# A transformer block on eight cores: finer projection slots in attention, loads a stage ahead, shared FFN weight space

## The edit

- Attention: a pair's projection units are spread over 32 slots (steps 1 and 2 of each four) instead of 16 (step 1). The two row sums and the copy of them move from the fourth step to the first step of the next four. The loads of x for the second sequence are issued two tiles earlier, and half of the weight pieces for the mean one step later.
- The output stage's weight and its first block of attention output are loaded during attention, into the space of buffers that are no longer used there. The first 20 of 32 chunks of the first FFN weight are loaded during the output stage, the other 12 at the start of the first FFN stage.
- Both FFN weights share one buffer `wq`: the chunks of the second are loaded over the first's in five parts, each when the second sequence's product has passed it.
- The row extremes of the first sequence are reduced in 8 units of two tiles within two groups, and not one tile per group over the second sequence. Its scales are stored then, and the first block of 512 rows is loaded and quantised in 16 units of 1024 columns during groups 22 to 29 of the first FFN stage.
- The extremes of the second sequence are reduced during the first block of the second FFN stage, in 8 units, and no longer between the stages.

```diff
         total = sum(cost(u[0]) for u in units)
-        at, acc = [[] for _ in range(17)], 0.0
+        at, acc = [[] for _ in range(33)], 0.0
         for u in units:
             at[min(last, int(acc / total * (last + 1)))].append(u)
             acc += cost(u[0])
         if 12 <= pi < NP2 - 1:
-            at[13].append(("n", pi + 1, 0, 0))
-            at[14].append(("b", pi + 1, 0, 0))
+            at[27].append(("n", pi + 1, 0, 0))
+            at[29].append(("b", pi + 1, 0, 0))
         current, owed = None, None
         for i in range(NSTEP):
             key = (pi, i)
             ops, done = [], []
-            if i % 4 == 1:
+            if i % 4 in (1, 2):
                 if i % NKT == 5 and pi * 4 + i // NKT > 0:
                     owed = pi * 4 + i // NKT - 1
-                todo = at[i // 4]
+                e = i // 4 * 2 + i % 4 - 1
+                todo = at[e]
...
             sy.dma_start(k.bvb[:], k.bv.partition_broadcast(128)).then_inc(q["bv_ld"], 16)
+    load_x(sy, k, NT128)
+    load_x(sy, k, NT128 + 1)
     pn = 0
...
             if pi < 4 and i in LN_STEPS:
-                t = NT128 + 4 * pi + LN_STEPS.index(i)
-                load_x(sy, k, t)
+                t = NT128 + 4 * pi + LN_STEPS.index(i) + 2
+                if t < 2 * NT128:
+                    load_x(sy, k, t)
             while pn < len(PIECES) and PIECES[pn][:2] == (pi, i):
...
+    sy.wait_ge(q["pj_mm"], PLAN.find("v", 3, NKT - 1).fin)
+    load_at(sy, k, 0)
...
+            if pi == 6 and i == 0:
+                g.wait_ge(q["l1_appp"], NT128)
+                g.wait_ge(q["pj_mm"], PLAN.find("t", 2 * NT128 - 1, 1).fin)
+                g.dma_start(k.wo3[:], k.wo).then_inc(q["wo_ld"], 16)
...
         if i % 4 == 3:
             for n in range(4):
                 values(te, k, G - 3 + n)
-            row_sums(te, k, G - 2)
-            row_sums(te, k, G)
+        if i % 4 == 0 and G > 0:
+            row_sums(te, k, G - 3)
+            row_sums(te, k, G - 1)
         for g, m in PLAN.steps[(pi, i)]:
             project(te, k, g, m)
+    row_sums(te, k, NG - 3)
+    row_sums(te, k, NG - 1)
     project(te, k, PLAN.last_spread, 0)
...
-                v.wait_ge(q["l_mm"], (blk + 1) * (NKT // 2))
-                if blk > 0:
-                    v.wait_ge(q["pj_mm"], PLAN.find("s", blk - 1, 0).fin)
-                v.tensor_copy(k.sumb[:], k.psum[:]).then_inc(q["l_cp"], 1)
+            if i % NKT == 0 and blk > 0:
+                copy_sums(v, k, blk - 1)
...
+    copy_sums(v, k, NP2 * 4 - 1)
...
+def copy_sums(v, k, blk):
+    q = k.sem
+    v.wait_ge(q["l_mm"], (blk + 1) * (NKT // 2))
+    if blk > 0:
+        v.wait_ge(q["pj_mm"], PLAN.find("s", blk - 1, 0).fin)
+    v.tensor_copy(k.sumb[:], k.psum[:]).then_inc(q["l_cp"], 1)
...
+def load_at(sy, k, t):
+    s, ti = divmod(t, NT128)
+    sy.dma_start(k.at4[t // 4 % 2][:].rearrange("p (c n) -> p c n", n=512),
+                 k.att_sp[s][:, :, ti * 128:ti * 128 + 512].rearrange("c p n -> p c n")
+                 ).then_inc(k.sem["at_ld"][t // 4 % 2], 16)
...
-                sy.dma_start(k.at4[t // 4 % 2][:].rearrange("p (c n) -> p c n", n=512),
-                             k.att_sp[s][:, :, ti * 128:ti * 128 + 512].rearrange("c p n -> p c n")
-                             ).then_inc(q["at_ld"][t // 4 % 2], 16)
+                if t > 0:
+                    load_at(sy, k, t)
...
-    g.dma_start(k.wo3[:], k.wo).then_inc(q["wo_ld"], 16)
+    for n in range(3):
+        load_wq(g, k, 0, n)
...
+        if G == NG1 + 4:
+            store_s2(sy, k, 0)
+            sy.wait_ge(q["h_mm"], NG1 * 2 * NT512)
+            for i in range(4):
+                sy.wait_ge(q["hs_st"][i], 16 * HC // 4)
+            load_ring(sy, k, 0)
...
+def store_s2(sy, k, s):
+    q = k.sem
+    sy.wait_ge(q["s2_ok"], s + 1)
+    sy.dma_start(k.s2_sp[s].rearrange("(t p) -> p t", p=128),
+                 k.s2s[:, s * NT128:(s + 1) * NT128],
+                 allow_slow_non_contiguous=True).then_inc(q["s2_st"], 16)
+FIRST = 6
+PARTS = (0, 4, 10, 20, 26, HC)
+def load_wq(g, k, w, n):
+    c0, c1 = PARTS[n:n + 2]
+    p0 = (c0 + FIRST) % HC
+    g.dma_start(k.wq[:, p0 * H:(p0 + c1 - c0) * H].rearrange("p (c n) -> p c n", n=H),
+                k.wf_sp[w][c0:c1].rearrange("c p n -> p c n")
+                ).then_inc(k.sem[("w1_ld", "w2_ld")[w]][n], 16)
 def pool_ffn1(g, k):
+    q = k.sem
+    load_wq(g, k, 0, 3)
+    load_wq(g, k, 0, 4)
+    for n in range(5):
+        if n == 2:
+            g.wait_ge(q["s2_st"], 16)
+            g.dma_start(k.s2c[:], k.s2_sp[0][0:512].partition_broadcast(128)
+                        ).then_inc(q["s2c_ld"], 16)
+        G = NG1 + (PARTS[n + 1] - 1) // 2
+        g.wait_ge(q["h_mm"], (G + 1) * 2 * NT512)
+        load_wq(g, k, 1, n)
...
-        if NG1 + 1 <= G < NSEQ * NG1 + 1:
-            tensor_amax(te, k, 0, G - NG1 - 1)
-    for ti in range(NT128):
-        tensor_amax(te, k, 1, ti)
+            if NG1 + 2 <= G < NG1 + 4:
+                tensor_amax(te, k, 0, (G - NG1 - 2) * NT512 + j)
...
-        if s == 0 and j == 0 and c in WPARTS:
-            te.wait_ge(q["w1_ld"][WPARTS.index(c)], 16)
+        if s == 0 and j == 0 and c in PARTS:
+            te.wait_ge(q["w1_ld"][PARTS.index(c)], 16)
...
+        place = (c + FIRST) % HC * H
...
-            mm = te.matmul(k.pwx[n % 3][:], k.w1q[:, c * H + kc * 128:c * H + (kc + 1) * 128],
+            mm = te.matmul(k.pwx[n % 3][:], k.wq[:, place + kc * 128:place + (kc + 1) * 128],
...
+    q = k.sem
+    n = s * NT128 // 2 + b
+    for base, buf in ((0, k.macc[s]), (256, k.mincc[s])):
+        for i in range(2):
+            ti = 2 * b + i
+            mm = te.matmul(k.pam[:, base + i * 128:base + (i + 1) * 128],
+                           buf[:, ti * 128:(ti + 1) * 128], k.ident[:], start=True, stop=True)
+    mm.then_inc(q["am_tp"], 1)
...
-        if NG1 + 2 <= G:
-            vector_amax(v, k, 0, G - NG1 - 2)
+            if NG1 + 2 <= G < NG1 + 4:
+                vector_amax(v, k, 0, (G - NG1 - 2) * NT512 + j)
+            if NG1 + 6 <= G < NG1 + 14:
+                u = (G - NG1 - 6) * 2 + j // 2
+                if j % 2 == 0:
+                    first_qmul(v, k, u)
+                else:
+                    first_qsub(v, k, u)
+        if G == NG1 + 3:
+            vector_scale2(v, k, o, 0)
...
-    vector_amax(v, k, 0, NT128 - 1)
-    vector_scale2(v, k, o, 0)
-    for ti in range(NT128):
-        vector_amax(v, k, 1, ti)
-    vector_scale2(v, k, o, 1)
+def first_qmul(v, k, u):
+    q = k.sem
+    if u == 0:
+        v.wait_ge(q["s2c_ld"], 16)
+    else:
+        v.wait_ge(q["qrnd0"], u)
+    if u % 4 == 0:
+        v.wait_ge(q["ring_ld"][u // 4], 16)
+    v.tensor_tensor(k.m1[:].rearrange("p (c n) -> p c n", n=512),
+                    k.xt[0][:, u * 1024:(u + 1) * 1024].rearrange("p (c n) -> p c n", n=512),
+                    k.s2c[:].unsqueeze(1).broadcast_to([128, 2, 512]),
+                    op=OP.mult).then_inc(q["qmul0"], 1)
+def first_qsub(v, k, u):
+    q = k.sem
+    v.wait_ge(q["qrnd0"], u + 1)
+    v.tensor_scalar(k.xt[0][:, u * 1024:(u + 1) * 1024], k.q1[:], -RM, None,
+                    op0=OP.add).then_inc(q["qsub0"], 1)
...
+            if NG1 + 5 <= G < NG1 + 13 and j % 2 == 0:
+                u = (G - NG1 - 5) * 2 + j // 2
+                a.wait_ge(q["qmul0"], u + 1)
+                if u > 0:
+                    a.wait_ge(q["qsub0"], u)
+                a.activation(k.q1[:], k.m1[:], AF.Identity, bias=k.posRM[:, 0:1], scale=1.0
+                             ).then_inc(q["qrnd0"], 1)
...
+            if n == 5:
+                store_s2(sy, k, 1)
...
-            if i == 0 and c % 4 == 0:
-                te.wait_ge(q["qsub"], idx * 8 + c // 4 + 1)
-            if n == 0 and c in WPARTS:
-                te.wait_ge(q["w2_ld"][WPARTS.index(c)], 16)
+            if i == 0 and c % 4 == 0 and idx > 0:
+                te.wait_ge(q["qsub"], (idx - 1) * 8 + c // 4 + 1)
+            if n == 0 and c in PARTS:
+                te.wait_ge(q["w2_ld"][PARTS.index(c)], 16)
+            if n < 4 and c in (8, 24):
+                tensor_amax(te, k, 1, 2 * n + c // 16)
+            place = (c + FIRST) % HC * H
...
-                               k.w2q[:, c * H + hh * 512:c * H + (hh + 1) * 512],
+                               k.wq[:, place + hh * 512:place + (hh + 1) * 512],
...
 def vector_ffn2(v, k, o):
-    for h in range(8):
-        vector_qmul(v, k, 0, h)
-        if h > 0:
-            vector_qsub(v, k, 0, h - 1)
-    vector_qsub(v, k, 0, 7)
...
+        if n < 4:
+            vector_amax(v, k, 1, 2 * n)
+            vector_amax(v, k, 1, 2 * n + 1)
+        if n == 3:
+            vector_scale2(v, k, o, 1)
```

More of the change, by code:

```diff
@@ L130, in pair @@
             units += [(kind, a, b, i) for i in range(size(kind))]
-        last = 15 if pi < 12 else 12
+        last = 31 if pi < 12 else 25
         total = sum(cost(u[0]) for u in units)
-        at, acc = [[] for _ in range(17)], 0.0
```

(86 more changed lines are left out.)

## The program it belongs to

```python
x = x + layernorm(attention(layernorm(x)) @ wo + bo)  # 16 heads of 64, rotary on the last 1024 rows
h = layernorm(x)
h = act_quant(h) @ weight_quant(w1).T                 # first FFN product, 1024 -> 4096
h = silu(depthwise_conv1d(h, conv_w, conv_b))         # 3 taps along the sequence, per channel
h = act_quant(h) @ weight_quant(w2).T                 # second FFN product, 4096 -> 1024
x = x + layernorm(h)
```

## Baseline

| what | value |
| --- | --- |
| time, median of 2 executions | 3071.49 us (2961.98 and 3181.01) |
| the profiled execution: its own time, its span | 2969.97 us, 2968.2 us |
| spans of the cores | 2950.7 to 2968.2 us |
| mean granted TensorE clock of the cores | 0.917 to 0.930 |
| TensorE busy with matmuls | 2399.4 us, 81% of the span |
| ScalarE, VectorE, GpSimd busy | 54%, 51%, 15% |
| median landing of a hidden-activation store (`hs_sp<-hsb`) | 3.4 us |

### One profiled run, no edit

The page is one execution under the profiler, slowest core; times in us unless marked ns, Lnnn a source line. Parts: engine busy times, 40 slices in busy tenths (PEclk is TensorE's granted clock), DMA queues, the critical chain, the costliest instruction groups (busy, mean ns, idle before and its releaser), DMA issues.

```text
span 2968.2 us, 43875 instructions; the slowest of 8 cores (2950.7 to 2968.2 us)
## 1 busy us (share of the span) xinstructions
PE 2399.4 (81%) x14580; PEld 906.0 (31%) x14580; DVE 1525.5 (51%) x2524; ACT 1604.8 (54%) x1661; POOL 440.9 (15%) x389
## 2 busy tenths in 40 slices
PE   3788887888888888887567452999999962999998
PEld 1222222223232332222123120344333320444443
DVE  3466656666655554444257467555555551443441
ACT  2466776888888888887546360222222221433431
POOL 0011110322222222220023120000000000111211
PEclk9778999999999999998788776999999985999999
DMA  4322223444432222310164534111111117444541
GB/s 120 94 77 77 77 84 84 133 118 128 133 98 71 79 69 77 79 52 15 37 187 136 149 100 128 43 61 68 72 57 58 58 58 211 157 142 151 168 136 71
DMA packets 128620, 290.25 MB, mean 98 GB/s; under 512 B 17681, under 2 KB 66833, under 8 KB 127762
## 3 DMA queue, kind: packets, MB, share of 16 engines
q1 hardware_dynamic: 120866, 254.94, 27.2%
q0 software_dynamic: 7536, 32.51, 5.1%
HBM read 210.84 MB, written 92.31 MB: 102 GB/s over the span
## 4 chain that ended last, share of the span: by engine, by line
PE 56%; DVE 12%; ACT 12%; issue 11%; DMA 8%; POOL 1%; ACTq 0%; DVEq 0%; SPq 0%; another core or an unknown queue 0%; POOLq 0%
PE pwx L1202 15%; PE p L1414 15%; ACT ptil L929 8%; PE sc L602 6%; PE pj L560 5%; PE acc L620 5%; PE pj L569 3%; PE pcx L1221 3%; PE psum L634 3%; DMA xa<-x 2%; DVE invr L738 1%; DMA xt<-hs_sp 1%; DVE bnbuf L1050 1%; DMA at<-att_sp 1%; DVE bnbuf L1051 1%
## 5 line engine op out<-in xcount | busy, mean ns | idle before, releaser
L929 ACT ACTIVATE ptil<-sc,negM 128x1024 bf16<-128x1024 f32 x1024 | 1072.9, 1111 | 263.1 <-PE sc L604 259.6
L1202 PE MATMUL pwx<-xt,w1q 128*128 128x512 bf16 x2048 | 474.1, 385 | 65.9 <-DMA w1q<-w1q_sp 23.1
L1414 PE MATMUL p<-w2q,xt 128*128 128x512 bf16 x2048 | 450.2, 383 | 61.9 <-DVE xt L1493 58.4
L602 PE MATMUL sc<-qres,kres 64*128 64x512 bf16 x1024 | 368.1, 396 | 118.7 <-ACT ptil L929 114.9
L1335 ACT ACTIVATE hsb<-pcx,convb_s 128x512 bf16<-128x512 f32 x256 | 161.6, 683 | 394.0 <-PE pcx L1221 394.0
L604 PE MATMUL sc<-qres,kres 64*128 64x512 bf16 x1024 | 373.8, 401 | 0.0
L1286 DVE TENSOR_TENSOR hsc<-pwx,c1f 128x512 bf16<-128x512 f32 x256 | 177.3, 694 | 256.9 <-PE pwx L1202 248.4
L620 PE MATMUL acc<-ptil,vres 128*64 128x512 bf16 x1024 | 290.0, 409 | 12.6 <-DVE accs L850 10.1
L1414 PEld LDWEIGHTS p<-w2q,xt 128*128 128x128 bf16 x2048 | 201.6, 99 | 310.2 <-issue 73.4
L1202 PEld LDWEIGHTS pwx<-xt,w1q 128*128 128x128 bf16 x2048 | 192.3, 99 | 332.4 <-issue 126.0
L622 PE MATMUL acc<-ptil,vres 128*64 128x512 bf16 x1024 | 290.4, 409 | 0.0
(11 more groups left out here) (154 smaller groups left out, 2392.9 us busy)
## 6 DMA issues: line engine op xcount, KB each, us to landing
wst<-w1l SPq DMA_DIRECT2D x64, 512.0 KB, 4.1
wst<-w2l SPq DMA_DIRECT2D x64, 512.0 KB, 4.7
hs_sp<-hsb SPq DMA_DIRECT2D x64, 512.0 KB, 3.4
xt<-hs_sp SPq DMA_DIRECT2D x32, 1024.0 KB, 12.8
xa<-x SPq DMA_DIRECT2D x32, 512.0 KB, 4.7
xrb<-x SPq DMA_DIRECT2D x32, 512.0 KB, 6.6
x_sp<-x2t SPq DMA_DIRECT2D x32, 512.0 KB, 3.1
x2r<-x_sp SPq DMA_DIRECT2D x32, 512.0 KB, 4.4
```

What stands on the lines that cost most here:

```text
L602: te.matmul(sc[:, 0:512], KK[0:64, kt * 128:(kt + 1) * 128], Q[0:64, qc * 512:(qc + 1) * 512], start=True, stop=True, tile_position=(0, 0))
L929: a.activation(k.ptil[G % 6][:], k.sc[G % 2][:], AF.Exp, bias=k.negM[:, pi:pi + 1], scale=1.0).then_inc(q["ex"], 1)
L1202: mm = te.matmul(k.pwx[n % 3][:], k.w1q[:, c * H + kc * 128:c * H + (kc + 1) * 128], k.xt[s][:, kc * T + j * 512:kc * T + (j + 1) * 512], ...
L1414: mm = te.matmul(k.p2[n % 3][:, hh * 512:(hh + 1) * 512], k.xt[idx % 2][:, base:base + 128], k.w2q[:, c * H + hh * 512:c * H + (hh + 1) * ...
```

## A guess before measuring

The prediction took the kernel as a chain of stages, bounded at joints where TensorE stands still, with the exponential as attention's floor. Its terms summed to 147 us from 2962, giving 2815 us, range 2765 to 2875.

## On the chip

The edit saved 4.1% of the run time.

The changed kernel takes 2840.03 us (median of 11 executions; before 2968.08 us, median of 10). The ratio of after to before is 0.9585, 95% interval 0.9569 to 0.9602: 123 us of some 2962 us. The profiled execution took 2832.46 us, its span is 2830.9 us. The medians still hold executions in which a die ran at a lower clock; the ratio does not.

The account below looks back on a forecast made before the run.

Parts of the forecast that it names:

- Between the FFN products: Joint before the second FFN product: it starts near 2431 us, ends near 2875 and not 2958, about 80 us off.
- Weights loaded ahead: Waits for weights disappear: 20 us taken of 27.4 before the output stage, 8 off before the first FFN product.
- fit into idle VectorE and ScalarE time: First FFN stage: the first block's quantisation units were to find room in idle engine time, with no cost counted.
- 9 us shorter: First FFN stage: spreading the extremes less thinly was to return some 9 us.
- breaking up the bursts of projection matmuls: Attention: even slots could return up to 115 us of TensorE's waits for exponentials; 30 off after added switches and lowered clock.
- Stretches with a lowered clock gain nothing: Attention: no gain where the clock is lowered, one reason for taking 30 us of up to 115.
- The way to end not faster: Attention: more switches make TensorE the bound, clock 1.00 to 0.75, adding some 215 us, about 3030; slower 0.02, within 2% 0.04.

## Review

### Why the sum came near while some of its steps failed

The prediction said 2815 us and faster; measured were 2840.03 us, 123 us less than before where 147 were forecast. The main cause of the gain: TensorE stands far less between the two FFN products (the stretch from the end of the first to the end of the second is 69 us shorter), and attention up to the output stage is shorter by 75 us. Of these, 21 are the output stage's weight, loaded ahead, and some 53 the early x loads together with projection units spread evenly over twice as many slots: with these two undone the stretch took 1343.5 us instead of 1290.7. A new stand of TensorE in the first FFN stage gave 20 back. That the sum came within 25 us is in part luck: attention gave some 24 us more than its share of the forecast, the first FFN stage 29 and the stretch behind it 11 less.

- **Between the FFN products, 80 us forecast, 69 measured.** The forecast took the reduction of the second sequence's extremes, the scales' store and the first block's load and quantisation out of this joint, estimated 15 us of remaining work and counted 444 us for the second product. The product does start 16.3 us after the last first-product matmul (2349.2 to 2365.5 us). The term that was too small is the product, 455 us from its start to its end: after 48 matmuls TensorE waits 7.0 us for the moved reduction of the extremes, which stands in VectorE's queue behind two quantisation units that wait for the next block, and then runs 32 matmuls in 8.99 us (granted clock 0.52 in the first 4.5 us) where the next 32 take 6.91. The shares within the joint were not as thought either: with the first block loaded and quantised between the products again, everything else as changed, the stretch grew by only 17 us. Of the other 52 us, 35 are an earlier start of the product and 17 a shorter product. The trace of before shows the extremes and the scales' store ahead of that start, and within the product waits for the first block's pieces, which came beside the whole second weight; no run put any of these back alone.
- **Weights loaded ahead, 20 and 8 us forecast.** Before the output stage the 20.1 us of the weight's load left the chain; from the last exponential to the first matmul of the output stage it is 11.2 us instead of 32.4. Before the first FFN product the wait fell from 23.1 to 14.7 us, 8.4, and what is left is the store of the row scales. Both as forecast, though of the second only 4 us reach the stage's length.
- **Quantisation units of the first block "fit into idle VectorE and ScalarE time" of the first FFN stage: this step failed.** Idle time there was, but not at that place in the queue. The store of the scales took 20.8 us and their load 8.6 us, and the first unit waited 25.5 us for them ahead of evictions that TensorE needed. The stage became 20 us longer instead of the 9 us shorter that the forecast took from reducing the extremes in fewer, larger units. With the quantisation units two groups later it took 606.5 us, 7 less than before the change: the units do fit then, and TensorE's 8.6 us of waits for the extremes in this stage are gone, about what was forecast. Since the early quantisation gained 17 us in the joint and cost 27 in the stage, it brought nothing as made: without it the kernel takes the same time, ratio to the old kernel 0.9576 against 0.9585. The Trainium skill states that "the DVE's queue is one in-order queue" (DVE: scalar operands, raw-bit mode, write accounting and state across instructions, section 5); the trace agrees, the eviction came 0.6 us after the unit that had waited 25.5 us.
- **Attention, 30 us by breaking up the bursts of projection matmuls: the mechanism was incomplete, and the size too small.** Apart from the weight the stretch lost some 53 us. The early loads of x, which the forecast left out, decide: with them alone undone the kernel was 47 us slower, with the slots and row sums alone undone 27 us, with both 56. While VectorE waits for x (48.5 us in twelve waits between 145 and 500 us in the old trace), it evicts nothing; TensorE stood 15.6 us in that stretch for four evictions from its projection banks alone, and its granted clock over that stretch is 0.88 instead of 0.98.
- **"Stretches with a lowered clock gain nothing": this step failed too.** Of the gain, 38 us lie in the first four pairs of heads, whose granted clock rose as just said, and 13 in the last two pairs, whose granted clock rose from 0.81 to 0.91 up to 0.91 to 0.96; the ten pairs between, at a granted clock of 0.98 to 0.99 before and after, became 3 us shorter. With late loads the even slots made the first four pairs 14 us longer and the last two 11 us shorter, which almost cancels; with early loads they shortened both, by 11 and 14 us.
- **In the middle of attention the evened slots moved a wait rather than removing it.** Between 500 and 1150 us ScalarE waited 89.5 us for scores before, and 91.6 us after, 64.2 of them for row sums, which had been put one step later while the exponentials kept six buffers. With a seventh buffer that wait is 2.2 us and the whole kernel 26 us faster.
- **The way to end not faster did not happen.** It had TensorE's clock fall from 1.00 to 0.75 through the 650 us in the middle of attention; the granted clock there is 0.99 after the change.

### What to carry to other kernels

Before work is moved into "idle time" of an engine, look where in that engine's queue it lands: a unit that waits for a transfer holds back everything behind it, and 25 us there stopped TensorE for 23. When two parts act on the same stretch, undo them singly and together: 47 and 27 us singly were 56 together, and without the early loads the even slots lost in the first pairs of heads what they won in the last. When a consumer is delayed by a step, count the buffers that it frees.

### What the runs showed of the hardware

A store of 8 KB of scales, written element by element, took 17.8 us in the old trace and 20.8 us in the new one, longer than a store of 512 KB of activations (median 3.4 us). The Trainium skill states that a strided last dimension becomes one descriptor per element (DMA: Bandwidth & Descriptors, Rules for kernel authors); the trace agrees, with 2288 packets under 512 B in the 80 us around the new store (2120 to 2200 us), which has 2048 values.

A piece of 1 MB of the first block landed in a median 35.6 us in the old joint, where the 8 MB of the second weight came at the same time, and in 15.0 us with the block loaded between the products again and the weight ahead, where only its last 1.5 MB did.
